# Second node stage of a two-layer graph network: a third result buffer, and x rows of four more chunks read from a table that GpSimd fills beside layer 1's store of sums

### Which function is being tuned?

```python
# layer 0: hypergraph attention convolution, twice (hconv), PReLU, residual
def hconv(x, W, att, b, row, col):
    xw = x @ W
    logits = leaky_relu((xw @ a_i)[row] + (xw @ a_j)[col], 0.2)
    alpha = segment_softmax(logits, col, N)
    edge_feat = B_inv[:, None] * segment_sum(alpha[:, None] * xw[row], col, N)
    return D_inv[:, None] * segment_sum(alpha[:, None] * edge_feat[col], row, N) + b
out1 = prelu(hconv(x, W1, ...), a);  out1 = prelu(hconv(out1, W2, ...) + x, a)
x = layernorm(x + out1)
# layer 1: edge network with scatter-add, normalization, residual
h = gelu(concat([H[src], edge_attr]) @ W1 + b1);  m = h @ W2 + b2
x = layernorm(x + layernorm(H + segment_sum(m, dst)) * gamma + beta)
```

### Which lines change?

Three things are changed. `SourceRows` takes a list of chunks; a second instance in layer 1's `running_sums` gathers the x rows of chunks 2, 8, 14 and 20 on GpSimd and stores them to the table, from the middle of the second half's scans on and ahead of GpSimd's wait for the store of sums. `second_rows` loads these four chunks, as it does the odd ones, and gathers only 10 even chunks. It has a third result buffer (in space of another tile, whose former content moves), so VectorE waits for the chunk three before rather than two before; the loops of VectorE and ScalarE are unrolled by six chunks instead of two.

```diff
+X_BESIDE_W1 = [1, 3, 5, 7, 9, 11, 13, 15, 17, 19, 21, 23, 25, 27]
+X_BESIDE_SUMS = [2, 8, 14, 20]
+X_LOADED = sorted(X_BESIDE_W1 + X_BESIDE_SUMS)
...
+def turns_of(size, eng, n, depth, body, tallies=()):
+    def live(c):
+        return [0 <= c - k < n for k in range(depth + 1)]
+    for c in range(size):
+        body(c, c // 2, c % size, live(c))
+    turns = (n - size) // size
+    with eng.Fori(0, turns, 1) as i:
+        for tally, each in tallies:
+            tally.loop(i, size * each)
+        for k in range(size):
+            body(i * size + (size + k), i * (size // 2) + (size // 2 + k // 2), k, [True] * (depth + 1))
+    for tally, each in tallies:
+        tally.end(turns, size * each)
+    for c in range(size + size * turns, n + depth):
+        body(c, c // 2, c % size, live(c))
...
 # running_sums, GpSimd, layer 1
                     scale_rows(nc.gpsimd, part, DVE_END, POOL_END).then_inc(pool_scaled, 1)
+                gp.wait_ge(summed, 130 + 65)
+                sources.gather(gp)
             gp.wait_ge(stored, 16 * len(pieces))
...
 # SourceRows.gather
-        for k in range(n):
+        for k, c in enumerate(self.chunks):
             wait(gp, self.kept[k % 2], 16 * (k // 2))
             for g in range(G):
-                t = (2 * k + 1) * G + g
+                t = c * G + g
...
 # second_rows
-        xs, v, ys, result = ([sb(f"{k}{n}", [P, G, D]) for n in range(2)] for k in ("x", "v", "y", "result"))
+        xs, v, ys = ([sb(f"{k}{n}", [P, G, D]) for n in range(2)] for k in ("x", "v", "y"))
+        result = [sb(f"result{n}", [P, G, D]) for n in range(2)]
+        result.append(B["orders"]["d"]["space"][:, 0:G * D].rearrange("p (g d) -> p g d", d=D))
...
-                    wait(dve, z_free, c - 3)
+                    wait(dve, z_free, c - 4)
...
-            turns(dve, C + 1, 3, body, [(fin, 4)])
+            turns_of(6, dve, C + 1, 3, body, [(fin, 4)])
...
-                elif c % 2 == 0:
+                elif c in X_LOADED:
+                    gp.dma_start(xs[c % 2][:, :, :], table[:, X_LOADED.index(c), :, :]).then_inc(x_loaded[c % 2], 16)
+                else:
                     gather(c)
-                else:
-                    gp.dma_start(xs[1][:, :, :], table[:, c // 2, :, :]).then_inc(x_loaded, 16)
```

More of the change, by code:

```diff
@@ L233, in program @@
         x_dst = dram("x_dst", [EP, D])
-        x_src = dram("x_src", [EP // 2, D])
+        x_src = dram("x_src", [len(X_LOADED) * G * P, D])
         record = dram("record", [EP, 2])
@@ L985, in running_sums @@
         records = Records(nc, ctx, B, 2) if layer == 0 else None
+        sources = SourceRows(nc, ctx, B, "xm", X_BESIDE_SUMS) if layer == 1 else None
         mask = B["ps"][1][:, 0:PARTS * (PT + 1)].rearrange("p (k t) -> p k t", k=PARTS)
@@ L1473, with __init__ @@
 class SourceRows:
[L1476 to L1479, removed]
+    def __init__(self, nc, ctx, B, name, chunks):
+        self.nc, self.B, self.chunks = nc, B, chunks
+        self.ring = [ctx.enter_context(nc.sbuf_tensor(f"{name}_ring{k}", [P, G, D], F32)) for k in range(2)]
+        self.inn, self.kept = ([semaphore(nc, ctx, f"{name}_{n}{k}") for k in range(2)] for n in ("in", "kept"))
     def gather(self, gp):
-        n = C // 2
-        table = self.B["x_src"].rearrange("(p c g) d -> p c g d", c=n, g=G)
+        n = len(self.chunks)
+        table = x_src_table(self.B)
         def keep(k):
             gp.wait_ge(self.inn[k % 2], 16 * G * (k // 2 + 1))
-            gp.dma_start(table[:, k, :, :], self.ring[k % 2][:, :, :]).then_inc(self.kept[k % 2], 16)
-        for k in range(n):
+            gp.dma_start(table[:, X_LOADED.index(self.chunks[k]), :, :], self.ring[k % 2][:, :, :]).then_inc(self.kept[k % 2], 16)
+        for k, c in enumerate(self.chunks):
             wait(gp, self.kept[k % 2], 16 * (k // 2))
             for g in range(G):
-                t = (2 * k + 1) * G + g
+                t = c * G + g
                 self.nc.gpsimd.indirect_dma_start(
@@ L1498, in gather, with x_src_table @@
         for k in range(2):
-            gp.wait_ge(self.kept[k], 16 * (n // 2))
+            gp.wait_ge(self.kept[k], 16 * len(range(k, n, 2)))
+def x_src_table(B):
+    return B["x_src"].rearrange("(p c g) d -> p c g d", c=len(X_LOADED), g=G)
 def conv_nodes(nc, B, layer):
@@ L1721, in first_rows @@
         lines = sb("lines", [TH, 2, FIXED, P])
-        sources, runs = SourceRows(nc, ctx, B), RunSums(nc, ctx, B, "hr", B["edge_w_space"][:, :].rearrange("p (g r) -> p g r", r=P))
+        sources, runs = SourceRows(nc, ctx, B, "xs", X_BESIDE_W1), RunSums(nc, ctx, B, "hr", B["edge_w_space"][:, :].rearrange("p (g r) -> p g r", r=P))
         block = ctx.enter_context(nc.Block())
@@ L2094, in second_rows @@
         y_stored, m_stored = [sem(f"y_stored{k}") for k in range(2)], sem("m_stored")
-        x_in, x_loaded = [sem(f"x_in{n}") for n in range(G)], sem("x_loaded")
+        x_in, x_loaded = [sem(f"x_in{n}") for n in range(G)], [sem(f"x_loaded{n}") for n in range(2)]
         attr_cleared, attr_in, edge_w_in = sem("attr_cleared"), sem("attr_in"), sem("edge_w_in")
         scattered = [sem(f"sc{n}") for n in range(G)]
-        runs = RunSums(nc, ctx, B, "gr", None, B["tmp_all"][0:TH, 0:FIXED * P].rearrange("p (a r) -> p a r", r=P))
+        runs = RunSums(nc, ctx, B, "gr", None, B["orders"]["d"]["space"][0:TH, G * D:G * D + FIXED * P].rearrange("p (a r) -> p a r", r=P))
         flipped, y_flipped, ms = (sb(n, [P, G * D]) for n in ("flipped", "y_flipped", "m"))
-        xs, v, ys, result = ([sb(f"{k}{n}", [P, G, D]) for n in range(2)] for k in ("x", "v", "y", "result"))
+        xs, v, ys = ([sb(f"{k}{n}", [P, G, D]) for n in range(2)] for k in ("x", "v", "y"))
+        result = [sb(f"result{n}", [P, G, D]) for n in range(2)]
+        result.append(B["orders"]["d"]["space"][:, 0:G * D].rearrange("p (g d) -> p g d", d=D))
         pre, factor = sb("pre", [P, G, D]), sb("factor", [P, G, D])
@@ L2105, in second_rows, with loaded, gathered @@
         dev, inv = sb("dev", [P, 2, G]), sb("inv", [P, 2, G])
-        dense = B["orders"]["d"]["space"][0:TH, 0:FIXED * P * 3].rearrange("p (a n) -> p a n", a=FIXED)
+        dense = B["tmp_all"][0:TH, 0:FIXED * P * 3].rearrange("p (a n) -> p a n", a=FIXED)
+        def loaded(c):
+            return sum(1 for k in X_LOADED if k <= c and k % 2 == c % 2)
+        def gathered(c):
+            return sum(1 for k in range(c + 1) if k not in X_LOADED)
         block = ctx.enter_context(nc.Block())
@@ L2116, in _, with body @@
             vec.memset(dense[96:TH, FIXED - 1, :], 0.0).then_inc(attr_cleared, 1)
-            def body(c, pair, slot, live):
+            def body(c, pair, place, live):
                 newest, second, third, oldest = live
+                slot, ready, made = place % 2, result[place % 3], result[(place + 1) % 3]
                 other = 1 - slot
@@ L2139, in body @@
                     for g in range(tiles(c - 3)):
-                        ins = vec.tensor_scalar(result[other][:, g, :], result[other][:, g, :], u_mean[:, g:g + 1],
+                        ins = vec.tensor_scalar(ready[:, g, :], ready[:, g, :], u_mean[:, g:g + 1],
                                                 u_inv[:, g:g + 1], ALU.add, ALU.mult)
@@ L2158, in body @@
                     for g in range(n):
-                        ins = vec.scalar_tensor_tensor(out=result[slot][:, g, :], in0=v[slot][:, g, :],
+                        ins = vec.scalar_tensor_tensor(out=made[:, g, :], in0=v[slot][:, g, :],
                                                        scalar=mean[slot][:, g:g + 1], in1=factor[:, g, :],
@@ L2162, in body @@
                     fin.after(ins)
-                    vec.tensor_tensor(result[slot][:, 0:n, :], result[slot][:, 0:n, :], wide(rows_["beta"][:, :], n), ALU.add)
+                    vec.tensor_tensor(made[:, 0:n, :], made[:, 0:n, :], wide(rows_["beta"][:, :], n), ALU.add)
                     vec.tensor_scalar(u_mean[:, :], u_total[:, :], -1.0 / D, B["beta_mean"][:, 0:1], ALU.mult,
@@ L2193, in body @@
                     n = tiles(c)
-                    for arrived in (x_in[0:n], [x_loaded])[slot]:
-                        pe.wait_ge(arrived, pair * 16 + 16)
+                    if c in X_LOADED:
+                        pe.wait_ge(x_loaded[slot], 16 * loaded(c))
+                    else:
+                        for arrived in x_in[0:n]:
+                            pe.wait_ge(arrived, 16 * gathered(c))
                     wait(pe, added, c)
@@ L2220, in _, with body @@
             fin = Finished(act, act_own)
-            def body(c, pair, slot, live):
+            def body(c, pair, place, live):
                 newest, second, third, oldest = live
+                slot, made = place % 2, result[(place + 1) % 3]
                 if second:
@@ L2261, in body @@
                     act.wait_ge(u_up, c - 1)
-                    squares(nc, fin, result[slot], u_mean, [factor[:, g, :] for g in range(n)], u_sq)
```

(17 more changed lines are left out.)

### What does the profiler show before the change?

One profiled execution on the slowest core, in us unless ns is written; L12 is line 12 of the kernel. 1 busy time (PEld: TensorE's weight loads), 2 busy tenths in 40 slices (PEclk: granted clock), 3 DMA queues, 4 the chain that ended last, 5 costly groups with the idle time before them and its releaser, 6 DMA issues. The chain is left out here.

```text
span 3544.6 us, 38519 instructions
## 1 busy us (share of the span) xinstructions
PE 1381.6 (39%) x4538; PEld 832.6 (23%) x4538; DVE 2667.6 (75%) x12392; ACT 1820.7 (51%) x7247; POOL 2358.3 (67%) x2420
## 2 busy tenths in 40 slices
PE   0011221002553554555530355577773343333331
PEld 0001010001222541222210122355552111333221
DVE  7886574614997986999978599578875886777775
ACT  0000221502882225888853488488884886555553
POOL 7775775677775537777751577377775775577776
PEclk9997555556777876777765677688886555655665
DMA  2222442223544653444422544355443444556552
GB/s 59 63 53 87 126 134 57 75 77 74 157 144 143 192 148 93 132 130 132 131 85 90 160 152 141 98 150 151 146 136 91 151 155 129 97 99 99 96 100 50
DMA packets 239683, 406.14 MB, mean 115 GB/s; under 512 B 54230, under 2 KB 162444, under 8 KB 238026
## 3 DMA queue, kind: packets, MB, share of 16 engines
q1 hardware_dynamic: 156498, 255.04, 21.1%
q0 software_dynamic: 78208, 140.93, 20.0%
q10 hardware_dynamic: 4856, 8.93, 0.8%
HBM read 230.49 MB, written 177.24 MB: 115 GB/s over the span
## 5 line engine op out<-in xcount | busy, mean ns | idle before, releaser
L1519 POOL DMA_INDIRECT big<-sums,s_dstart_i x392 | 374.8, 956 | 137.6 <-issue 131.5
L2353 POOL DMA_INDIRECT out_rows<-g_result,s_scatter x196 | 207.4, 1058 | 88.9 <-issue 57.7
L1464 POOL DMA_INDIRECT back<-record,edge_of x196 | 190.1, 970 | 90.4 <-issue 57.6
L2685 POOL DMA_INDIRECT v_y<-mixed,dst_gather x196 | 189.7, 968 | 90.5 <-issue 46.9
L2353 POOL DMA_INDIRECT out_rows<-v_result,d_scatter x196 | 196.7, 1004 | 75.2 <-issue 55.4
L910 POOL DMA_INDIRECT gd_ring<-in_x,dst_gather x196 | 185.9, 949 | 91.0 <-issue 57.6
L616 POOL DMA_INDIRECT big<-in_x,src_gather x196 | 190.3, 971 | 67.7 <-issue 61.2
L2396 POOL DMA_INDIRECT big<-mixed_m,src_gather x196 | 187.3, 956 | 67.0 <-issue 59.4
L1107 POOL DMA_INDIRECT big<-hidden,src_start_i x196 | 187.6, 957 | 63.6 <-issue 57.9
L1110 POOL DMA_INDIRECT aj<-hidden_aj,dst_start_i x196 | 187.9, 959 | 59.7 <-issue 58.5
L1648 PE MATMUL psum<-s_space,big 128*128 128x128 f32 x588 | 107.7, 355 | 235.7 <-DVE s_space L1641 157.2
(11 more groups left out here) (638 smaller groups left out, 6726.4 us busy)
## 6 DMA issues: line engine op xcount, KB each, us to landing
zc_x<-in_x SPq DMA_DIRECT2D x38, 625.0 KB
out_rows<-zc_result SPq DMA_DIRECT2D x38, 625.0 KB
zn_x<-in_x SPq DMA_DIRECT2D x36, 625.0 KB
out_rows<-zn_result SPq DMA_DIRECT2D x36, 625.0 KB
sums<-big SPq DMA_DIRECT2D x12, 1848.0 KB, 10.2
hidden<-h_hid SPq DMA_DIRECT2D x28, 462.0 KB
x_dst<-gd_ring SPq DMA_DIRECT2D x28, 448.0 KB
hr_keys<-sorted_keys SPq DMA_DIRECT2D x28, 448.0 KB
```

The costliest lines, as they stand in the source:

```text
L1464: gp.indirect_dma_start(out=self.B["back"][:, t, :], out_offset=None, in_=self.B["record"], in_offset=bass.IndirectOffsetOnAxis(ap=self.B[ ...
L1519: gp.indirect_dma_start(out=big[:, t, :], out_offset=None, in_=B["sums"][layer], in_offset=bass.IndirectOffsetOnAxis(ap=B["s_dstart_i"][:, ...
L2353: gp.indirect_dma_start(out=B["out"], out_offset=bass.IndirectOffsetOnAxis(ap=B[name][:, t:t + 1], axis=0), in_=result[c % 2][:, g, :], in ...
L2685: gp.indirect_dma_start(out=ys[c % 2][:, g, :], out_offset=None, in_=B["mixed"], in_offset=bass.IndirectOffsetOnAxis(ap=B["dst_start_t"][: ...
```

### How long did it take before?

| What | Value |
|---|---|
| median of three runs (lowest to highest) | 3547.96 us (3546.59 to 3548.48) |
| profiled execution, its time and span | 3546.3 us, 3544.6 us |
| busy share of the span | VectorE 75%, GpSimd 67%, ScalarE 51%, TensorE 39% |
| second node stage, 2400 to 2550 us: busy | ScalarE 125.5, VectorE 121.3, TensorE 114.7, GpSimd 110.8 us of 150 us |

### What did the forecast say?

GpSimd was taken to limit the second node stage and to finish last in layer 1's sums. About 25 us gained in the stage less 20 us lost in the sums gave about 5 us gained, 3543 us, range 3528 to 3558.

### What happened to the run time?

The edit hardly moved the run time (-0.17%).

The kernel takes 3540.99 us (median of 19 runs, 3535.64 to 3548.36) against 3548.48 us before (19 runs, 3544.17 to 3553.06): 7.5 us less by the medians. The ratio of the two is 0.9983, 95% interval 0.9976 to 0.9989, which is 6 us less (4 to 8.5). The profiled execution took 3540.0 us, span 3538.3 us.

What follows compares the result with a forecast made beforehand.

Steps and rivals of the forecast that it cites:

- The forecast of 25 us gained and 20 us lost: Whole kernel: second node stage gains about 25 us, layer 1's running sums end some 20 us later; about 5 us gained.
- The filling of four chunks: Layer 1's running sums: gathering four chunks on GpSimd at 13.1 us each needs about 52 us, with 34.6 us free.
- The forecast's way to the slower side: Layer 1's sums: x rows' stores queue behind 6 MB of sums, four chunks take 65 us; 3558 us; slower given 0.22.
- the stage's gain as a sum of separate terms: Second node stage: 20 us for chunks 8, 14, 20, 2 us for chunk 2, perhaps 3 us for the third buffer.
- 6.7 us for each of three chunks turned from gather to load: Second node stage, full pipeline: seven gathers of 9.1 us replaced by a 2.4 us load, for chunks 8, 14, 20.
- 2 us for chunk 2: Second node stage: chunk 2 is brought while the pipeline fills, before the first scatter, so its load gives little, 2 us.
- perhaps 3 us for the third buffer: Second node stage: VectorE can run ahead, but GpSimd still waits for each landing and stays the limit; perhaps 3 us.
- the forecast charged every load turn with 2.4 us: Second node stage: a load instead of gathers, with the wait for the preceding scatters' landing, costs GpSimd 2.4 us.
- The forecast's other case: Second node stage: VectorE's waits for a buffer vanish altogether, making the kernel clearly faster, near 3528 us.

### Why the total was right and one step in the stage was wrong

The main cause of the outcome: the second node stage became 27.1 us shorter (407.4 to 380.3 us from first to last scatter), which needed the four loads and the third buffer together, and layer 1's sums ended 21.5 us later because GpSimd was still gathering x rows. 5.6 us were left in the traces; the medians are 3540.99 us against 3548.48 us (ratio 0.9983, about 6 us).

1. **The forecast of 25 us gained and 20 us lost, 3543 us, came near in both terms.** The stage gave 27.1 us and the sums took 21.5 us. The kernel with the filling left out, in which the four chunks are computed from other x rows, took 3522.0 us and its sums ended as early as before, so the cost is the filling. That the gain came out so near is in part luck, as it was added up from terms that don't add (step 3).

2. **The filling of four chunks was forecast at about 52 us, and took 53.3 us**, though not in the way of the forecast, which took 13.1 us a chunk from the earlier stage. The first two chunks took 17.2 us with no wait (1930.28 to 1947.49). Then one wait of 10.0 us came for the landing of a store of 448 KB, which was issued while the store of sums was under way; the next store of the same size cost a wait of 2.5 us. The forecast's way to the slower side, 65 us through stores queued behind the sums, was in the right place with too large a size. That 52 and 53.3 us are so close is in part luck: without a wait a chunk took 8.6 us, and that one wait made up for it.

3. **The step that failed: the stage's gain as a sum of separate terms**, 6.7 us for each of three chunks turned from gather to load (20 us), 2 us for chunk 2, and perhaps 3 us for the third buffer. Neither the loads nor the buffer gains anything by itself. With the loads alone and two buffers the stage took 407.2 us and the kernel 3567.0 us (ratio 1.0052, 1.0036 to 1.0069): all that the loads saved went into waiting. With the third buffer alone the stage took 407.6 us and the kernel didn't change (ratios 0.9997 and 0.9996, intervals across 1). Only together do they take off 27.1 us: the same loads are worth nothing with two buffers (407.4 to 407.2 us) and 27.3 us with three (407.6 to 380.3 us).

4. **Why the loads alone gave nothing:** the forecast charged every load turn with 2.4 us, the load and the wait for the last scatters' landing. With two buffers and several load turns in a row this wait became 4.7 and 6.0 us. VectorE starts on a new result when a landing frees its buffer, and SyncE's three transfers of 448 KB (a load of keys, the stores to `mixed` and `mixed_m`) follow that start by 7.3 to 7.5 us in nearly every turn, before and after the change; so the whole turn runs in step with the landings, and with gathers left out the transfers came within some 2 us of the last scatter of the chunk. In the kernel before they came 4.3 to 5.0 us ahead of it in every load turn, and the wait was at most 2.3 us. In the gather turns the seven gathers had hidden such a landing; a load hides 0.6 us. With only SyncE's transfers moved behind the landing, the scatters landed 2.3 us after issue where it had been 4.4 us (medians), GpSimd's waits for landings fell from 64.4 to 25.9 us, the stage to 395.3 us, and the kernel to 3553.7 us. That is 12 of the 27 us; the rest of what the landings gave back went into waits of GpSimd for VectorE (27 us). The third buffer frees VectorE's start from the landing: in one chunk the transfers then lay at 2464.6 to 2466.6 us, with scatters from 2462.4 to 2471.2 us, and VectorE had results ready. That the third buffer's whole worth lies in this shift and in results made ahead is read from the waits; the 15 us that remain weren't divided further.

5. **Why the buffer alone gave nothing** (forecast: perhaps 3 us) has the cause that the forecast named: GpSimd limits the stage. VectorE's waits for a buffer vanished (42.6 us before) and TensorE waited 20.1 us for gathered x rows in their place, ScalarE 33.0 us for TensorE. The forecast's other case, 3528 us if VectorE's waits vanish altogether, fails on the same: with the whole change they did vanish, and the kernel took 3541 us. GpSimd itself paused ahead of its scatters for 35.7 us of landings and 5.7 us of results in the 407.6 us, and issued in most of the rest. A wait for a buffer that GpSimd frees is not a reserve while GpSimd pauses for little else than landings.

6. **Chunk 2 was forecast to be worth little (2 us), and was.** With chunk 2 gathered in the stage as before, its turn beside the sums fell away (11.6 us), and the kernel took 3532.8 us, 8 us less than the change as made. From the first gather of x rows to the first scatter the stage took 60.3 us with this gathering and 60.5 us with the load, since GpSimd waits for VectorE there. Three chunks are better than four.

On the landings the Trainium skill's page "DMA: Bandwidth & Descriptors", section "Queues, rings and completion order", says that each DMA engine takes turns between the queues that have work for it, and that a semaphore's increment lands only after every earlier write of that engine, whichever queue it came from. The trace agrees: the same store was waited for 10.0 us beside the store of sums and 2.5 us after it, and the scatters' landing 6.0 us behind SyncE's transfers and at most 2.3 us with these moved. Which of the two rules does it, no run here tells apart.

### What carries over to other kernels?

When an engine's turn consists of issuing transfers and then waiting for them to land, taking work out of the turn uncovers the landing: price what is left by the landing in that arrangement, not by the shortest one in the trace. Look at what other queues issue just ahead of the last transfer; moving it took 12 us off a stage of 407 us here. Before filling a pause, count its length chunk by chunk: 34 us of GpSimd's time beside the store of sums were free here, three chunks ended 7.4 us behind them, and a fourth, worth little where it was used, cost another 11.6 us.

### What did the runs show of the hardware?

A DMA of GpSimd landed late when larger transfers of another queue had been issued just before. A 448 KB store was waited for 10.0 us beside the store of sums, where the next was waited for 2.5 us. A chunk's scatters of 64 KB were waited for 4.65 to 5.99 us where the last of SyncE's three 448 KB transfers was issued at most 1.2 us before the last scatter, and at most 2.3 us in the kernel before, where it was issued 4.3 to 5.0 us ahead. GpSimd's rate of issue didn't suffer beside the scans and the store of sums: 0.94 us each and 0.30 us between, as in the gathers of sums that follow (0.94 us in the median of 392).
